# Group norm with linear attention: another order of loads, stores, statistics and transposes

**Trace summary.** One profiled execution on the slowest core, in us unless ns is written; L12 is line 12 of the kernel. 1 busy time (PEld: TensorE's weight loads), 2 busy tenths in 40 slices (PEclk: granted clock), 3 DMA queues, 4 the chain that ended last, 5 costly groups with the idle time before them and its releaser, 6 DMA issues.

```text
span 1367.0 us, 25506 instructions
## 1 busy us (share of the span) xinstructions
PE 1184.9 (87%) x10260; PEld 422.1 (31%) x10260; DVE 930.1 (68%) x1139; ACT 291.2 (21%) x579; POOL 645.3 (47%) x1002
## 2 busy tenths in 40 slices
PE   0799989889898998979989898998979989898895
PEld 0333233333332323323332333323323332333321
DVE  4486866758677585776848667585775958667555
ACT  3222112222121221212211122221212221122220
POOL 0417255452744526355462545527355463645524
PEclk9999989999999999999999899999999999999998
DMA  9924948769495794948769486694958859487457
GB/s 244 233 62 139 263 131 237 217 175 260 131 255 169 202 275 129 257 143 235 229 170 259 124 243 204 183 270 122 265 148 237 241 149 264 143 239 208 105 143 246
DMA packets 83173, 271.70 MB, mean 199 GB/s; under 512 B 16752, under 2 KB 16752, under 8 KB 83056
## 3 DMA queue, kind: packets, MB, share of 16 engines
q1 hardware_dynamic: 43376, 140.02, 38.0%
q10 hardware_dynamic: 39680, 130.06, 32.6%
HBM read 135.79 MB, written 134.22 MB: 198 GB/s over the span
## 4 chain that ended last, share of the span: by engine, by line
PE 63%; DVE 12%; issue 9%; DMA 7%; POOL 5%; ACT 3%; SPq 1%; ACTq 0%; DVEq 0%; POOLq 0%
PE ps_p L657 33%; PE ps_ring L725 16%; PE ps_S L683 7%; DMA X<-in_x_dram 6%; DVE bn L836 5%; DVE X L885 4%; DVE xT L849 3%; POOL scale_a L336 2%; PE ps_S L708 2%; ACT k_rows L473 2%; PE ps_misc L668 2%; PE ps_ring L694 1%; PE ps_misc L637 1%; DMA out_dram<-X 1%; PE ps_S L702 1%
## 5 line engine op out<-in xcount | busy, mean ns | idle before, releaser
L657 PE MATMUL ps_p<-X,W_fold 32*128 32x512 f32 x4096 | 520.0, 632 | 17.7 <-POOL W_fold L342 17.7
L885 DVE TENSOR_TENSOR X<-ps_ring,X 128x1024 f32<-128x1024 f32 x201 | 245.5, 1222 | 248.8 <-PE ps_ring L725 248.8
L836 DVE BATCH_NORM_STATS2 bn<-X 128x6 f32<-128x512 f32 x512 | 316.7, 674 | 67.9 <-DMA X<-in_x_dram 67.8
L725 PE MATMUL ps_ring<-q_rows,VK 64*32 64x512 f32 x3936 | 279.0, 624 | 43.8 <-DVE X L885 39.8
L849 DVE STREAM_TRANSPOSE xT<-X 128x1024 f32<-128x1024 f32 x256 | 304.3, 1220 | 16.8 <-PE ps_S L683 16.8
L363 POOL TENSOR_SCALAR X<-X,scale_a,beta 128x1024 f32<-128x1024 f32 x256 | 301.7, 1192 | 13.4 <-issue 13.4
L657 PEld LDWEIGHTS ps_p<-X,W_fold 32*128 32x128 f32 x4096 | 198.0, 192 | 290.0 <-issue 266.4
L683 PE MATMUL ps_S<-xT,kT 128*64 128x512 f32 x1024 | 260.4, 626 | 1.0 <-ACT kT L486 0.7
L370 POOL TENSOR_TENSOR X<-k_rows,X 128x1024 f32<-128x1024 f32 x45 | 105.9, 2353 | 217.7 <-ACT k_rows L502 217.7
L336 POOL TENSOR_TENSOR scale_a<-gvar,minus_half 128x10 f32<-128x10 f32 (+1 forms) x32 | 52.8, 1649 | 129.1 <-ACT gvar L422 129.1
L725 PEld LDWEIGHTS ps_ring<-q_rows,VK 64*32 64x32 f32 x3936 | 45.7, 106 | 195.8 <-DVE X L885 117.2
(11 more groups left out here) (73 smaller groups left out, 467.5 us busy)
## 6 DMA issues: line engine op xcount, KB each, us to landing
X<-in_x_dram SPq DMA_DIRECT2D x272, 256.0 KB, 5.4
out_dram<-X SPq DMA_DIRECT2D x256, 256.0 KB, 3.6
out_dram<-X ACTq DMA_DIRECT2D x256, 256.0 KB, 5.7
X<-in_x_dram ACTq DMA_DIRECT2D x240, 256.0 KB, 4.7
X<-in_L_conv_Wv_dram SPq DMA_DIRECT2D x1, 1024.0 KB, 8.1
bv_all<-in_L_conv_bv_dram SPq DMA_DIRECT2D x1, 256.0 KB, 15.8
X<-in_L_conv_Wq_dram SPq DMA_DIRECT2D x1, 128.0 KB, 3.8
X<-in_L_conv_Wk_dram SPq DMA_DIRECT2D x1, 128.0 KB, 5.7
```

Of the source, the lines that this page charges most:

```text
L657: mm = nc.tensor.matmul(ps_p[:, r, :], W_fold[r * Q:(r + 1) * Q, g, :], X[p % 2][r * Q:(r + 1) * Q, g, h * TN:(h + 1) * TN], start=(g == 0 ...
L725: nc.tensor.matmul(banks[r * Q:(r + 1) * Q, h, :], VK[h * D:(h + 1) * D, g * Q:(g + 1) * Q], q_rows[p % 2][h * D:(h + 1) * D, r, :], start ...
L836: last = nc.vector.bn_stats(bn[:, g, h, :], X[p % 2][:, g, h * TN:(h + 1) * TN])
L885: nc.vector.tensor_tensor(y, out_banks(p, g), y, ALU.add).then_inc(s_done, 1)
```

**Old kernel.**

| | before |
|---|---|
| median of 3 runs | 1371.2 us (1365.91 to 1374.78) |
| profiled execution, its own time | 1368.83 us |
| span in the profile | 1367.0 us |
| TensorE matmul busy | 1184.9 us (87%) |
| VectorE busy | 930.1 us (68%) |
| GpSimd busy | 645.3 us (47%) |
| ScalarE busy | 291.2 us (21%) |
| HBM | 135.79 MB read, 134.22 MB written, 198 GB/s over the span |
| TensorE idle ahead of the group sums (L619), until VectorE's msum | 72.0 us, 15 times, the longest 25.6 us |
| TensorE idle ahead of the outputs (L725), until VectorE's result | 39.8 us, 29 times |
| VectorE idle until a load of x | 67.8 us, 20 times |
| mean granted TensorE clock | 0.957 |

**Task.**

```python
def conv(x, Wq, bq, Wk, bk, Wv, bv, gamma):      # x here is the normalised image
    xf = x.reshape(b, c, n)
    q = einsum('bcn,dc->bdn', xf, Wq) + bq[None, :, None]
    k = einsum('bcn,dc->bdn', xf, Wk) + bk[None, :, None]
    v = einsum('bcn,oc->bon', xf, Wv) + bv[None, :, None]
    vk = einsum('bcn,bdn->bcd', v, k)
    out = einsum('bcd,bdn->bcn', vk, q).reshape(b, c, h, w)
    return gamma * out + x

x = x + conv(group_norm(x), Wq, bq, Wk, bk, Wv, bv, gamma)
```

**Change tried.**

- SP loads all four quarters of an image's last part (from the third image on); ScalarE's load of its half, which stood behind the copies of VK, is gone.
- The small inputs (the biases and gamma) are loaded behind the first image's loads, and what uses them waits later.
- ScalarE's list becomes store, copy out of the ring, load; its loads of parts 0 to 5 stand further ahead, that of part 5 ahead of the copies of k for the second half. The copy of q stands behind the store of the last part and the variance.
- TensorE: the sum over the next image's first batch (`mean_product`) stands ahead of the second pair's sum, that of the variance ahead of the fifth's.
- VectorE: two statistics of the next image are taken ahead of the loop over the quarters of the slots, the first batch is ended one result earlier, and the results of slots 14 and 15 have one and two transposes fewer ahead of them.

```diff
--- before.py
+++ after.py
@@ -251,16 +251,14 @@
             for c in range(PARTS):
                 for r in (0, 1):
                     load_part(sp, 0, c, r)
-                if c == 1:
-                    with nc.allow_non_contiguous_dma(reason="one bias per partition"):
-                        sp.dma_start(b_raw[0:D, :], bq.rearrange("(p a) -> p a", a=1)).then_inc(s_small, 16)
-                        sp.dma_start(b_raw[D:P, :], bk.rearrange("(p a) -> p a", a=1)).then_inc(s_small, 16)
-                        sp.dma_start(gamma_col[:, :], gamma.rearrange("(a n) -> a n", a=1).to_broadcast([P, 1]))\
-                            .then_inc(s_small, 16)
-                    sp.dma_start(bv_all[:, :], bv.rearrange("(a n) -> a n", a=1).to_broadcast([P, C]))\
-                        .then_inc(s_small, 16)
 
             sp.wait_ge(s_x[0][PARTS - 3], R * 16)
+            with nc.allow_non_contiguous_dma(reason="one bias per partition"):
+                sp.dma_start(b_raw[0:D, :], bq.rearrange("(p a) -> p a", a=1)).then_inc(s_small, 16)
+                sp.dma_start(b_raw[D:P, :], bk.rearrange("(p a) -> p a", a=1)).then_inc(s_small, 16)
+                sp.dma_start(gamma_col[:, :], gamma.rearrange("(a n) -> a n", a=1).to_broadcast([P, 1]))\
+                    .then_inc(s_small, 16)
+            sp.dma_start(bv_all[:, :], bv.rearrange("(a n) -> a n", a=1).to_broadcast([P, C])).then_inc(s_small, 16)
             sp.dma_start(Wv_nat, Wv.rearrange("(o p) c -> p o c", p=P)).then_inc(s_wv, 16)
             for c in range(PARTS):
                 if c == SCRATCH // PART:
@@ -274,7 +272,8 @@
                     for r in (0, 1):
                         store_part(sp, p, c, r)
                     if p + 2 < IMAGES:
-                        for r in (0, 1):
+
+                        for r in (0, 1) if c < PARTS - 1 else range(R):
                             load_part(sp, p + 2, c, r)
             for c in range(PARTS):
                 for r in range(R):
@@ -380,10 +379,6 @@
             pool.wait_ge(s_wc, 1 + 1)
             deviations(0, 0)
             fold(0, 0)
-
-            pool.wait_ge(s_small, 4 * 16)
-            nc.gpsimd.tensor_scalar(bv_all[:, :], bv_all[:, :], all_n[:, 0:1], 1.0, ALU.mult, ALU.mult)\
-                .then_inc(s_bvn, 1)
             for p in range(IMAGES + 1):
                 first, tail = p == 0, p == IMAGES
                 if not first:
@@ -394,6 +389,11 @@
                     fold(p, 1)
                     pool.wait_ge(s_table, (p + 1) * BATCHES)
                     scaled_deviations(p)
+                if first:
+
+                    pool.wait_ge(s_small, 4 * 16)
+                    nc.gpsimd.tensor_scalar(bv_all[:, :], bv_all[:, :], all_n[:, 0:1], 1.0, ALU.mult, ALU.mult)\
+                        .then_inc(s_bvn, 1)
                 if not first:
                     for g in range(7, 12):
                         residual(p - 1, g)
@@ -530,39 +530,42 @@
             last.then_inc(s_wc, 1)
             mean_taken(0, 0)
             variance_taken(0, 0)
-            act.wait_ge(s_small, 4 * 16)
             for p in range(IMAGES + 1):
                 first, tail = p == 0, p == IMAGES
                 stores = not first and not tail
                 if not first:
                     vk_copies(p - 1)
-                    load(p, PARTS - 1)
                 if not tail:
                     mean_taken(p, 1)
                 if stores:
                     store(p - 1, 0)
                 if not tail:
                     variance_taken(p, 1)
-                    shifts_taken(p)
                 if stores:
                     load(p + 1, 0)
                     store(p - 1, 1)
+                if first:
+                    act.wait_ge(s_small, 4 * 16)
+                if not tail:
+                    shifts_taken(p)
+                if stores:
+                    load(p + 1, 1)
                 if not tail:
                     bias_taken(p)
                     k_out(p, 0, 0)
                     k_out(p, 0, 1)
                     ksum_taken(p)
+                if stores:
+                    store(p - 1, 2)
+                if not tail:
                     kT_taken(p, 0, 0)
-                if stores:
-                    load(p + 1, 1)
-                    store(p - 1, 2)
-                if not tail:
                     kT_taken(p, 0, 1)
                 if stores:
+                    load(p + 1, 2)
                     for g in range(SLOTS0 + 2, SLOTS0 + 8, 2):
+                        store(p - 1, g // PART - 1)
                         take_out(p - 1, g)
-                        load(p + 1, g // PART - 2)
-                        store(p - 1, g // PART - 1)
+                        load(p + 1, g // PART - 1)
                 if first:
                     for c in range(CC):
                         act.wait_ge(s_wt, 2 + c)
@@ -572,18 +575,18 @@
                     k_out(p, 1, 1)
                     kT_taken(p, 1, 0)
                 if stores:
-                    load(p + 1, PARTS - 3)
                     store(p - 1, PARTS - 2)
                 if p + 1 < IMAGES:
                     mean_taken(p + 1, 0)
                 if not tail:
                     kT_taken(p, 1, 1)
-                    q_out(p)
                 if stores:
                     load(p + 1, PARTS - 2)
                     store(p - 1, PARTS - 1)
                 if p + 1 < IMAGES:
                     variance_taken(p + 1, 0)
+                if not tail:
+                    q_out(p)
                 if not tail:
                     sum_taken(p)
                 if tail:
@@ -784,21 +787,21 @@
                     output(p - 1, G - 2)
                 if not tail:
                     sum_pair(p, 1, 0)
-                    sum_pair(p, 1, 1)
-                if not first:
-                    output(p - 1, G - 1)
                 if p + 1 < IMAGES:
                     mean_product(p + 1, 0)
                 if not tail:
+                    sum_pair(p, 1, 1)
+                if not first:
+                    output(p - 1, G - 1)
+                if not tail:
                     sum_pair(p, 1, 2)
                     transpose_k(p, 1, 1)
-                    for i in range(3, 6):
-                        sum_pair(p, 1, i)
+                    sum_pair(p, 1, 3)
                 if p + 1 < IMAGES:
                     variance_product(p + 1, 0)
                 if not tail:
-                    sum_pair(p, 1, 6)
-                    sum_pair(p, 1, 7)
+                    for i in range(4, EACH):
+                        sum_pair(p, 1, i)
 
 
         @block.vector
@@ -913,25 +916,29 @@
                     q_out(p)
                 if not first:
                     result(p - 1, SLOTS0)
-                taken = 0
+                if p + 1 < IMAGES:
+                    statistics(p + 1, 0)
                 for v in range(FOURS):
                     if not first:
                         result(p - 1, SLOTS0 + 1 + 2 * v)
                     if p + 1 < IMAGES:
-                        statistics(p + 1, taken)
-                        taken += 1
+                        statistics(p + 1, 3 * v + (v == 0))
+                    if not tail and v < FOURS - 1:
+                        transpose_ahead(p, XTS + 2 * v)
                     if not first and v < FOURS - 1:
                         result(p - 1, SLOTS0 + 2 + 2 * v)
-                    if not tail:
-                        transpose_ahead(p, XTS + 2 * v)
+                    if not tail and v < FOURS - 1:
                         transpose_ahead(p, XTS + 2 * v + 1)
-                    if p + 1 < IMAGES:
-                        for _ in range(1 if v in (0, FOURS - 1) else 2):
-                            statistics(p + 1, taken)
-                            taken += 1
+                    if p + 1 < IMAGES and v < FOURS - 1:
+                        statistics(p + 1, 3 * v + 1 + (v == 0))
+                        if v > 0:
+                            statistics(p + 1, 3 * v + 2)
+                if not tail:
+                    transpose_ahead(p, EACH + XTS - 2)
                 if not first:
                     result(p - 1, G - 2)
                 if not tail:
+                    transpose_ahead(p, EACH + XTS - 1)
                     transpose_ahead(p, EACH + XTS)
                 if not first:
                     result(p - 1, G - 1)
@@ -939,7 +946,7 @@
                     for i in range(EACH + XTS + 1, 2 * EACH):
                         transpose_ahead(p, i)
                 if p + 1 < IMAGES:
-                    for g in range(taken, LEFT):
+                    for g in range(10, LEFT):
                         statistics(p + 1, g)
```

More of the change, by code:

```diff
@@ L554, in _ @@
                     ksum_taken(p)
-                    kT_taken(p, 0, 0)
                 if stores:
-                    load(p + 1, 1)
                     store(p - 1, 2)
                 if not tail:
+                    kT_taken(p, 0, 0)
                     kT_taken(p, 0, 1)
```

(10 more changed lines are left out.)

**Estimate beforehand.** TensorE was taken to set the pace, busy 1184.9 of 1367.0 us; a net 7 to 8 us an image, about 107 us over 14 to 15 images, gave 1264 us, 8 in 10 between 1215 and 1335.

**After the run.** Faster: a run takes 6.2% less time than it did.

| | after |
|---|---|
| median | 1283.05 us (1279.94 to 1286.53) |
| kernel before, on the same chip | 1368.56 us (1362.73 to 1374.78) |
| ratio after to before | 0.9375 (95% interval 0.9323 to 0.9428) |
| profiled execution, its own time | 1286.53 us |
| span in the profile | 1284.8 us (before 1367.0) |

A forecast was written before the change was run, and what follows sets the result against it.

The forecast's parts named there:

- The small inputs: At the start of the kernel: loading the biases and gamma later gains the first image about 1 us.
- the last part's load: TensorE's wait for an image's last part: SP issues the load some 6 us earlier, saving 6.9 us an image with its clock.
- The rival: From the follow-up: order of results or ScalarE's list brings the gain; SP loads alone gain under 20 us; no chance given.
- the stall at 773 us: TensorE's sum for the second batch of statistics waits 3.57 us for the image's last part, then an output 0.68 us.
- The clock: Outputs and projections behind the last part's stall: the lower granted clock costs some 2.7 us more, gone with the stall.
- The new order of results and sums: At the last output: the result comes 2.4 us forward, with what follows 4 to 5 us an image.
- What is given back: Loads ahead of the copies of k and the bias wait for stores: 2 to 4 us and up to 1.5 us.
- The net forecast: Per image, after new waits at the copies of k and the bias: a gain of 7 to 8 us.
- The gross: Per image, last part's stall with its clock plus new order of results, before new waits: about 11.5 us.

**Why the prediction was right, and what was mis-sized.**

**The main cause is the last part's load.** Before, ScalarE's list had the load of its half of an image's last part behind the copies of VK, some 6 us after the buffer came free (an estimate: the store at 754.02 plus the 5.7 us that such a store takes to land in the median; the load left at 765.68). ScalarE was not busy then: it stood 6.92 us for the matmuls ahead of the first copy of VK. VectorE's statistics, TensorE's group sum and the outputs all waited for that load in each of 14 images. ScalarE's timeline before, then VectorE's:

```profile
754.02 1.06 ACTq L243 DMA_DIRECT2D out_dram<-X  x2
...
765.63 0.47 ACT L494 ACTIVATE VK<-ps_S,gamma_col 64x256 f32<-64x256 f32 x1 [6.92 <-PE ps_S L708]
```

```profile
770.53 2.47 DVE L836 BATCH_NORM_STATS2 bn<-X 128x6 f32<-128x512 f32 x4 [3.91 <-DMA X<-in_x_dram]
```

With only these loads moved to SP the kernel took 1287.75 us against 1369.6 (ratio 0.9411), nearly all of the 0.9375 of the whole change, and an image 76.86 in place of 82.47 us. The last part's loads had all left 7.3 us behind ScalarE's store, in place of 12.5 before: 5.2 us earlier, where the forecast was some 6, and still more than the wait. The rival, that the order of results or ScalarE's list brings the gain, is ruled out by it. Whether an earlier place in ScalarE's own list would have done as well as SP was not tried.

**The size of that term.** The prediction put it at 6.9 us an image; moved alone it brought 5.6. The mechanism was right and two parts of the sum were too large. The prediction read it from the stall at 773 us, the longest of them (3.57 us), with one of the two largest losses behind it: there the matmuls lost 2.67 us. Over all 14 images that loss is 1.39 to 2.67 us, 2.14 in the mean (the sixteen outputs and sixteen projections behind the sum, less 1.09 and 2.00 us). And of the wait for a result behind the sum, 0.47 to 0.68 us, 0.42 stays. The wait itself is (72.0 - 25.6) / 14 = 3.3 us. Together 3.3 + 2.1 + 0.1 = 5.5 us.

**The clock.** The prediction counted the low clock as part of the stall and took it to go with the stall. It did: the same matmuls are busy 1151.2 us with the last part's loads moved and 1184.9 us before, so 33.7 of the 80.1 us between the two profiled spans are records that got shorter, and the rest is waiting. In the kernel after, the low clock is back where TensorE waits long for the copies of k: at 471.51 us it had waited 2.67 us, the outputs behind took 1.96 us and not 1.09, the granted clock of the stretch from 471 to 481 us is 0.50 (the lower of the two levels, 1.2 GHz), and that image took 83.2 us. After 1.70 us of waiting, at 703.66, it stayed at full clock. TensorE's timeline in the kernel after, then two windows of it (length, busy time of PE, PEld, DVE, ACT and POOL with counts, then granted clock, DMA share, GB/s):

```profile
471.51 1.08 PE L671 MATMUL ps_misc<-identity,k_rows 128*128 128x128 f32 x4 [2.67 <-ACT k_rows L473]
472.52 1.96 PE L728 MATMUL ps_ring<-q_rows,VK 64*32 64x512 f32 x16
```

```profile
471.00:481.00 10.00, 9.49 (x48) 2.55 (x50) 3.57 (x5) 1.14 (x3) 1.20 (x5) 0.50 0.68 200
701.00:706.00 5.00, 3.30 (x30) 0.87 (x26) 3.56 (x6) 2.82 (x3) 0.41 (x2) 1.00 0.99 271
```

The Trainium skill (TensorE: Matmul & The Clock Gate, HAM oscillation) describes this pattern, a wait for data at each turn of a loop after which the matmuls start cold. The trace of before agrees: behind each of its 14 waits of 3.1 to 3.6 us for the last part the matmuls took 1.39 to 2.67 us longer.

**The new order of results and sums.** It was to bring 4 to 5 us an image. Alone it brought 1.1 (ratio 0.9858), on top of the last part's loads 1.0. The step that failed: the prediction took VectorE's two transposes and four statistics as all that held the result, but in the new order the statistics of slots 8 and 9 come earlier than their part lands, and with the new order alone VectorE waited 1.4 to 3.5 us an image for it. TensorE's wait for that result fell from 2.1 to 2.6 us only to 0.8 to 2.1 in 12 of the 14 images, and a wait for the transposed x came up, 9.1 us in all where it was 0.2. ScalarE's earlier loads cure both (in the kernel after, VectorE waits at no place more than 0.76 us for a load from the third image on, and TensorE 0.7 us in all for the transposed x); they do it at the price of the next point.

**What is given back.** The prediction named both places, loads that stand ahead of the copies of k and of the bias and wait for a store. Both are there: TensorE waits 25.4 us in all for ScalarE's copies of k (`k_rows`) and 12.3 for `ksum_rows`, which stands behind the bias, which were 1.2 and nothing before, and ScalarE's list of waits in the kernel after shows what for:

```profile
ACT k_rows L473 <- DMA out_dram<-X: 63.3, 14, 5.6
ACT b_fold L446 <- DMA out_dram<-X: 51.8, 14, 4.7
```

The Trainium skill (DMA: Bandwidth & Descriptors, Anatomy of one DMA) says, in its section on the GpSimd path, that DMA engines do not wait on semaphores and that any such wait happens on the issuing sequencer; these rows agree for ScalarE's queue, since ScalarE's compute stands still for a store whose data it does not need. The wait for the store is not the whole of the 63.3 us: the issues of the load itself, 1.2 to 3.0 us each, are 24.5 us of it, and before, these copies stood 39.6 us for GpSimd. TensorE pays for what comes on top. At k the forecast of 2 to 4 us with low clock was close: with the load of part 5 (the sixth) behind the copies and the rest as in the kernel after, the kernel takes 1265.87 us, ratio 0.924 in place of 0.9375, 17 us less. A third place was missed: the copy of the variance (`gvar`) behind the issue of the load of part 6 and the store of part 7, which costs TensorE about 1.1 us an image once the copies of k no longer do ((19.8 - 4.0) / 14). ScalarE's new list as a whole costs more than it brings: with the small inputs early in both, the kernel took 1286.25 us with it and 1273.59 us without it (ratios to before 0.9401 and 0.9296; intervals 0.9359 to 0.9444 and 0.9248 to 0.9344), and 13.5 of the 17.6 us between their profiled spans are slower records of the same matmuls.

**The sum.** The net forecast of 7 to 8 us an image is what the best images of the kernel after show (74.6 us); the mean is 5.2 us. The gross was 11.5 us in the forecast and is nearer 9, by an estimate: 5.6 for the last part, and for the new order, with its part landed in time, 76.86 - 75.55 = 1.3 us by the run with the copies of k freed, plus the 0.8 and 1.1 us that it still loses at `ksum_rows` (11.1 / 14) and at the folded weights, in place of 4 to 5. What was given back is of the forecast's size. So over the 14 images 73.2 us were gained where about 107 were forecast, and 1264 us was forecast and 1283.05 measured. The next point, worth more than forecast, hid some 5 us of the miss, by the trace.

**The small inputs.** The prediction gave them 1 us, by their bytes. They are worth 6 to 7 us at the start: with them early the first group sum starts at 34.71 us, with them late at 27.49. In the five kernels that load them early the second image's second group sum starts at 111.7 to 113.6 us, in the two that load them late at 105.5 and 105.7. Early, they make VectorE wait 8.37 us for the image's third part, as this row of its timeline in the kernel before shows:

```profile
25.11 2.47 DVE L836 BATCH_NORM_STATS2 bn<-X 128x6 f32<-128x512 f32 x4 [8.37 <-DMA X<-in_x_dram]
```

From 14 to 25 us the DMA engines moved 254 GB/s with the small loads among the image's, and 318 GB/s without. Which of the four loads costs most, the columns of single words or the broadcast of bv to 128 partitions, was not tried. In the times this part is within the measurement's uncertainty; it is shown by the trace only.

**What to carry to other kernels.**

A load that waits for a buffer should be issued as soon as the buffer is free, and from a list in which nothing urgent stands behind it: moving one load out of ScalarE's list, where it stood behind copies that were not due yet, was worth 82 us of 1370, and the new list that puts other loads ahead of copies took some 13 us back. Before a stall is priced it should be read in several images and not in one, with the matmuls at low clock behind it. When an order on one engine is moved forward, ask what its inputs' arrival then is: here a wait for a result became a wait for a load.

**What the runs showed of the hardware that was not expected.**

Small loads among large ones cost far more than their bytes. Their 257 KB, with bv's 256 KB the most of it, would take about 1 us at 254 GB/s, an estimate from the rate of that stretch; moved behind the first image they let its first group sum start at 27.49 us, in place of 33.90 in the kernel before and 34.71 in the kernel after with the small inputs early again. Their own landing times say less. In the kernel before, bv took 15.8 us from issue to landing and gamma's 0.5 KB 13.7 us, and 4.5 us each behind the first image; but the image's own loads from SP took 14.6 us in the median of the first 40 us, in both kernels, so these times do not set the small loads apart:

```profile
X<-in_x_dram SPq DMA_DIRECT2D x29, 256.0 KB, 14.6
bv_all<-in_L_conv_bv_dram SPq DMA_DIRECT2D x1, 256.0 KB, 15.8
```

Why they cost the image's loads more than their bytes stays open.
